# Smaller first transfers, a shared first normalisation and four projection buffers in an attention and feed-forward layer

## What was changed

Context 0 arrives in four transfers, each with a semaphore of its own, and token tile 0 between them. The query weights are laid out and loaded in two halves. The constant rows of the bias are issued by the sync engine in place of the scalar one, and with the mask's rows they stand ahead of token tiles 4 to 6 and context 1. Tiles 0 to 2 are normalised by ScalarE as x * rstd + shift, where shift is minus the mean times rstd, multiplied on GpSimd; their transposes and that of tile 3 go to four banks, copied by ScalarE (0 and 2) and VectorE (1 and 3). The first row scores of context 1 go to banks 6 and 7 in place of 0 and 1, and the wait for context 1's values stands behind them. The normalisation of tile 5 stands at the end of unit 3 in place of unit 4. `hn` has four buffers, two of them in the keys' tile.

```diff
@@ vector, start @@
+            def measure(t):
+                dve.wait_ge(x_in[t], 16)
+                dve.bn_stats(stats[:, t, :], x_sb[:, t, :]).then_inc(stats_done, 1)
+
+            def moments(t):
+                dve.wait_ge(stats_done, t + 1)
+                dve.bn_aggr(mv[:, t, :], stats[:, t, :]).then_inc(mv_done, 1)
+                dve.wait_ge(mv_done, t + 1)
+                dve.tensor_scalar(rstd[:, t:t + 1], mv[:, t, 1:2], LN_EPS, None, ALU.add).then_inc(var_done, 1)
+                if t < 3:
+                    dve.tensor_scalar(shift[:, t:t + 1], mv[:, t, 0:1], -1.0, None, ALU.mult).then_inc(less_mean, 1)
...
-            normalised(0, 3)
+            measure(0)
+            moments(0)
...
+            measure(3)
+            moments(3)
+            dve.wait_ge(rstd_done, 4)
+            dve.tensor_scalar(xn[:, 3, :], x_sb[:, 3, :], mv[:, 3, 0:1], rstd[:, 3:4], ALU.subtract, ALU.mult).then_inc(xn_done, 1)
+            for t in (1, 3):
+                dve.wait_ge(xt_done, t + 1)
+                dve.tensor_copy(xn_t[:, :, t * P:(t + 1) * P], bank[TOKEN_BANK[t]][:, :].rearrange("p (c n) -> p c n", c=KD)) \
+                    .then_inc(xt_moved, 1)
             normalised(4, NT - 1)
@@ gpsimd, start @@
                 pool.tensor_tensor(rstd[:, t:t + 1], rstd[:, t:t + 1], half_pow[:, :], ALU.pow).then_inc(rstd_done, 1)
+                if t < 3:
+                    pool.wait_ge(rstd_done, t + 1)
+                    pool.wait_ge(less_mean, t + 1)
+                    pool.tensor_tensor(shift[:, t:t + 1], shift[:, t:t + 1], rstd[:, t:t + 1], ALU.mult).then_inc(shift_done, 1)
...
-            pool.wait_ge(wq_in, 16)
+            pool.wait_ge(wq_in[1], 16)
@@ scalar, start @@
+            def normalise_first(t):
+                act.wait_ge(shift_done, t + 1)
+                act.activation(xn[:, t, :], x_sb[:, t, :], ACT.Identity, bias=shift[:, t:t + 1], scale=rstd[:, t:t + 1]) \
+                    .then_inc(xn_first, 1)
+
+            normalise_first(0)
             copy_keys(0, K_FIRST[0])
-            for g in range(G):
-                act.dma_start(k_bias[DH * g + 1:DH * g + AROWS, :], k_rows).then_inc(rows_in, 16)
-            for s in range(2):
-                act.dma_start(q_bias[:, s, :], q_rows).then_inc(rows_in, 16)
+            normalise_first(1)
+            normalise_first(2)
+            turned(0)
+            turned(2)
             copy_values(0, V_FIRST[0])
-            for t in range(4):
-                turned(t)
@@ sync @@
+            def load_first(c):
+                sp.dma_start(ctx_sb[:, 0, c, :], ctx_t[0][:, c * NKEY:(c + 1) * NKEY]).then_inc(first_in[c], 16)
+
             sp.dma_start(wk_sb[:, :, :], wk.rearrange("p (c n) -> p c n", c=KD)).then_inc(wk_in, 16)
-            load_ctx(0)
+            load_first(0)
+            load_first(1)
+            load_x(0)
+            load_first(2)
+            load_first(3)
+            load_x(1)
             sp.dma_start(wv_sb[:, :, :], wv.rearrange("p (c n) -> p c n", c=KD)).then_inc(wv_in, 16)
-            for t in range(4):
-                load_x(t)
-            sp.dma_start(wqo[:, :, :], wq.rearrange("p (c n) -> p c n", c=KD)).then_inc(wq_in, 16)
+            load_x(2)
+            load_x(3)
+            for h in range(2):
+                sp.dma_start(q_w[:, h, :, :], wq[:, h * KD * N // 2:(h + 1) * KD * N // 2].rearrange("p (c n) -> p c n", c=KD)) \
+                    .then_inc(wq_in[h], 16)
+            for g in range(G):
+                sp.dma_start(k_bias[DH * g + 1:DH * g + AROWS, :], k_rows).then_inc(rows_in, 16)
+            for s in range(2):
+                sp.dma_start(q_bias[:, s, :], q_rows).then_inc(rows_in, 16)
+            sp.wait_ge(mask_ready, 1)
+            for g in range(G):
+                sp.dma_start(k_bias[DH * g:DH * g + 1, :], mask_less[:, :]).then_inc(bias_in, 16)
             for t in range(4, NT):
                 load_x(t)
             load_ctx(1)
-            sp.wait_ge(mask_ready, 1)
-            for g in range(G):
-                sp.dma_start(k_bias[DH * g:DH * g + 1, :], mask_less[:, :]).then_inc(bias_in, 16)
@@ tensor, start @@
                 for c in range(KD):
+                    if b == 0:
+                        pe.wait_ge(first_in[c], 16)
                     last = pe.matmul(bank[at][:, 0:NKEY], wk_sb[:, c, :], ctx_sb[:, b % 2, c, :],
...
+        TOKEN_BANK = (4, 5, 2, 3, 4, 5, 4)
...
             def turn(t):
-                pe.wait_ge(xn_done, t + 1)
-                if t > 1:
-                    pe.wait_ge(xt_copied, t - 1)
+                if t < 3:
+                    pe.wait_ge(xn_first, t + 1)
+                else:
+                    pe.wait_ge(xn_done, t - 2)
+                if t == 6:
+                    pe.wait_ge(xt_copied, 3)
...
-            pe.wait_ge(wq_in, 16)
-            pe.wait_ge(xt_copied, 4)
+            pe.wait_ge(wq_in[0], 16)
+            pe.wait_ge(xt_copied, 2)
+            pe.wait_ge(xt_moved, 2)
             queries(0)
             queries(1)
...
             first_rows(0)
+            pe.wait_ge(wq_in[1], 16)
             queries(2)
...
             pe.wait_ge(k_copied, 2)
-            pe.wait_ge(v_copied, 2)
-            row_scores(1, 0, 0, B01)
+            row_scores(1, 0, 0, B67)
             row_scores(1, 0, 1, B23)
             queries(4)
+            pe.wait_ge(v_copied, 2)
@@ feed-forward, vector @@
-UNIT_NORMALISE = {2: 4, 4: 5, 8: 6}
+UNIT_NORMALISE = {2: 4, 8: 6}
...
                     quantize_rest(SUM_UNIT[n])
+                if n == 3:
+                    normalise(5)
                 if n > 1:
                     add_square(n - 2)
@@ projection @@
-        hn = wqo[:, 0:2, :]
+        k_flat = k_sb[:, :, :].rearrange("p s n -> p (s n)")
+        hn = (wqo[:, 0, :], wqo[:, 1, :], k_flat[:, 0:N], k_flat[:, N:2 * N])
...
-                if half and j > 1 and j % 2:
-                    dve.wait_ge(odd_lo, j // 2)
-                elif half and j > 1:
-                    dve.wait_ge(h_lo, KH + j // 2)
-                elif m > 1:
-                    dve.wait_ge(h_lo, m - 1)
-                dve.tensor_tensor(hn[:, m % 2, 0:HALF_N[half]], slots[half][j], bank[RMS_BANK[half]][:, 0:HALF_N[half]],
+                if half and j > 3 and j % 2:
+                    dve.wait_ge(odd_lo, j // 2 - 1)
+                elif half and j > 3:
+                    dve.wait_ge(h_lo, KH + j // 2 - 1)
+                elif m > 3:
+                    dve.wait_ge(h_lo, m - 3)
+                dve.tensor_tensor(hn[m % 4][:, 0:HALF_N[half]], slots[half][j], bank[RMS_BANK[half]][:, 0:HALF_N[half]],
```

More of the change, by code:

```diff
@@ L113, in layer @@
         rstd = sb("rstd", [P, NT], F32)
+        shift = sb("shift", [P, 3], F32)
         half_pow = sb("half_pow", [P, 1], F32)
@@ L141, in layer @@
         acc = (ffn_f32[:, 5 * N:5 * N + small], ffn_f32[:, 4 * N:5 * N])
-        hn = wqo[:, 0:2, :]
+        k_flat = k_sb[:, :, :].rearrange("p s n -> p (s n)")
+        hn = (wqo[:, 0, :], wqo[:, 1, :], k_flat[:, 0:N], k_flat[:, N:2 * N])
         y_sb = wqo[:, 2:4, :]
+        q_w = wqo[:, :, :].rearrange("p a b -> p (a b)").rearrange("p (h c n) -> p h c n", h=2, c=KD)
         diag = wk_sb[:, :, :]
@@ L166, in layer @@
         x_in = [sem(f"x_in{t}") for t in range(NT)]
-        id_in, wq_in, wo_in, wk_in, wv_in, gm_in, rows_in, mask_in, bias_in = (
-            sem(n) for n in ("id_in", "wq_in", "wo_in", "wk_in", "wv_in", "gm_in", "rows_in", "mask_in", "bias_in"))
+        id_in, wo_in, wk_in, wv_in, gm_in, rows_in, mask_in, bias_in = (
+            sem(n) for n in ("id_in", "wo_in", "wk_in", "wv_in", "gm_in", "rows_in", "mask_in", "bias_in"))
+        wq_in = [sem(f"wq_in{h}") for h in range(2)]
         ctx_in = [sem(f"ctx_in{s}") for s in range(2)]
+        first_in = [sem(f"first_in{c}") for c in range(KD)]
         w_in = [sem(f"w_in{i}") for i in range(KD + 1)]
@@ L175, in layer @@
                              "xn_done", "mask_ready"))
-        xt_done, xt_copied, q_done, q_copied, kt_done, k_copied, v_done, v_copied = (
-            sem(n) for n in ("xt_done", "xt_copied", "q_done", "q_copied", "kt_done", "k_copied", "v_done", "v_copied"))
+        less_mean, shift_done, xn_first = (sem(n) for n in ("less_mean", "shift_done", "xn_first"))
+        xt_done, xt_copied, xt_moved, q_done, q_copied, kt_done, k_copied, v_done, v_copied = (
+            sem(n) for n in ("xt_done", "xt_copied", "xt_moved", "q_done", "q_copied", "kt_done", "k_copied", "v_done", "v_copied"))
         mx_done, mx_read, max_h, max_split, mt_done, max_copied = (
@@ L319, in _ @@
                 pool.wait_ge(h_hi, KH + j + 1)
-                pool.tensor_tensor(low_of(1, j), hn[:, j % 2, 0:HALF_N[1]], high_of(1, j), ALU.subtract).then_inc(odd_lo, 1)
+                pool.tensor_tensor(low_of(1, j), hn[j % 4][:, 0:HALF_N[1]], high_of(1, j), ALU.subtract).then_inc(odd_lo, 1)
         @block.scalar
@@ L345, in turned @@
                 act.wait_ge(xt_done, t + 1)
```

(54 more changed lines are left out.)

## What the kernel has to compute

```python
x = x + attention(layernorm(x), ctx, ctx, mask, Wq, Wk, Wv, Wo)
# attention: Q = q @ Wq / sqrt(32); K = ctx @ Wk; V = ctx @ Wv
#   w = softmax(where(mask, Q K^T + slope * (k - q), lowest)); (w @ V) @ Wo
x = x + ffn(layernorm(x))
# ffn: gu = x @ ternary(w_gate_up).T; h = silu(gate) * up
#   hn = h * rsqrt(mean(h * h) + eps); hn @ ternary(w_proj).T
```

## Where the time went without the edit

| | before |
|---|---|
| median of 3 runs | 383.95 us (383.9 to 384.0) |
| the profiled execution | 384.75 us, span 382.7 us |
| mean granted clock | 0.996 |
| TensorE busy | 370.9 us, 97% |
| VectorE, ScalarE, GpSimd busy | 270.8, 163.8, 59.7 us |
| chain that ended last | TensorE 84%, VectorE 7%, ScalarE 3% |
| landing of the mask's rows in `k_bias`, from issue | 13.3 us (median of 4) |

### Its profile

The page is one execution under the profiler, slowest core; times in us unless marked ns, Lnnn a source line. Parts: engine busy times, 40 slices in busy tenths (PEclk is TensorE's granted clock), DMA queues, the critical chain, the costliest instruction groups (busy, mean ns, idle before and its releaser), DMA issues.

```text
span 382.7 us, 5843 instructions
## 1 busy us (share of the span) xinstructions
PE 370.9 (97%) x2304; PEld 179.9 (47%) x2304; DVE 270.8 (71%) x458; ACT 163.8 (43%) x240; POOL 59.7 (16%) x55
## 2 busy tenths in 40 slices
PE   8799999999999999999999999999999999999796
PEld 3555546353535444454334455565444444444242
DVE  2624544689797989888977479789978888878310
ACT  1222234364545555462706635367544355334100
POOL 0310200140405050505111100000010000124200
PEclk9899999999999999999999999999999999999999
DMA  8994399420202020000000000000000000001101
GB/s 304 287 205 87 90 205 199 140 82 1 83 2 81 2 83 1 2 2 1 2 1 2 1 2 2 0 2 0 2 1 0 2 0 3 0 27 37 47 27 55
DMA packets 8582, 19.77 MB, mean 52 GB/s; under 512 B 1727, under 2 KB 4159, under 8 KB 8299
## 3 DMA queue, kind: packets, MB, share of 16 engines
q1 hardware_dynamic: 4604, 12.52, 10.2%
q0 software_dynamic: 3152, 6.29, 9.0%
q10 hardware_dynamic: 799, 0.60, 0.7%
HBM read 23.78 MB, written 1.84 MB: 67 GB/s over the span
## 4 chain that ended last, share of the span: by engine, by line
PE 84%; DVE 7%; ACT 3%; POOL 2%; issue 2%; DMA 1%; SPq 0%; POOLq 0%; DVEq 0%
PE pair L1018 24%; PE pair L1048 8%; PE pair L754 7%; PE pair L819 6%; PE pair L767 6%; PE pair L798 6%; PE pair L740 5%; PE pair L747 5%; PE pair L806 5%; PE pair L779 3%; PE pair L813 3%; PE pair L763 3%; DVE row_max L509 2%; ACT e_sb L372 2%; PE pair L775 2%
## 5 line engine op out<-in xcount | busy, mean ns | idle before, releaser
L1018 PE MATMUL pair<-x2t,w_sb 128*128 128x384 f16 (+1 forms) x512 | 99.6, 352 | 0.0
L509 DVE TENSOR_REDUCE row_max<-pair 112x2 f32<-112x750 f32 x64 | 57.7, 934 | 30.6 <-PE pair L767 30.6
L1018 PEld LDWEIGHTS pair<-x2t,w_sb 128*128 128x128 bf16 x512 | 50.0, 98 | 47.8 <-issue 2.0
L372 ACT ACTIVATE e_sb<-pair 125x896 f32<-125x896 f32 x48 | 42.3, 917 | 17.1 <-PE pair L779 16.7
L767 PE MATMUL pair<-k_sb,q_all 32*112 32x375 f32 x256 | 33.0, 473 | 0.0
L448 ACT ACTIVATE ffn_f<-pair 128x384 f32<-128x384 f32 (+1 forms) x32 | 17.2, 538 | 31.4 <-PE pair L1018 31.3
L754 PE MATMUL pair<-xo_t,wqo 128*128 128x448 f32 x64 | 27.4, 576 | 0.8 <-ACT xo_t L346 0.8
L288 POOL TENSOR_TENSOR w_hat<-w_hat,w_sb 128x1024 bf16<-128x1024 bf16 x6 | 12.7, 2121 | 89.6 <-DVE row_max L509 89.6
L531 DVE RECIPROCAL rec<-pair 128x448 f32<-128x448 f32 x8 | 23.6, 2949 | 3.6 <-PE pair L806 3.6
L377 ACT ACTIVATE w2abs<-w_sb 128x1024 bf16<-128x1024 bf16 x24 | 25.3, 1055 | 0.6 <-DVE w_hat L545 0.6
L819 PE MATMUL pair<-wqo,xo_t 128*128 128x512 f32 x56 | 25.5, 598 | 0.0
(11 more groups left out here) (99 smaller groups left out, 500.5 us busy)
## 6 DMA issues: line engine op xcount, KB each, us to landing
ctx_sb<-ctx_t SPq DMA_DIRECT2D x8, 750.0 KB, 4.2
w_sb<-w_gu POOLq DMA_DIRECT2D x4, 1024.0 KB, 11.4
w_sb<-w_proj POOLq DMA_DIRECT2D x1, 2048.0 KB, 23.7
x_sb<-x SPq DMA_DIRECT2D x7, 256.0 KB, 5.8
out<-wqo SPq DMA_DIRECT2D x7, 256.0 KB, 2.0
wqo<-wq SPq DMA_DIRECT2D x1, 1024.0 KB, 7.9
wqo<-wo SPq DMA_DIRECT2D x1, 1024.0 KB, 5.6
q_bias<-max_sb SPq DMA_DIRECT2D x32, 1.8 KB
```

Source lines behind the costliest of these rows:

```text
L372: act.activation(e_v[:, c, 2 * p:2 * p + 2, :], pair[at][0:KC, :, 0:RS], ACT.Exp).then_inc(exp_done, 1)
L509: dve.tensor_reduce(row_max[:, 2 * p:2 * p + 2, r], pair[at][0:S, :, 0:NKEY], AX_X, ALU.max) \
L1018: last = pe.matmul(bank[to][:, 0:cols], w_gu_v[:, j, c, col:col + P], x2t[:, part, c, at:at + cols], start=(c == 0 and part == 0), stop=(c ...
```

## Forecast, written ahead of the run

The prediction took TensorE, busy for 97% of the span, to bound the kernel. Its terms 1.3 + 1.6 + 0.5 + 0.7 + 2.1 = 6.2 us off 383.95 gave 377.7 us, range 375.8 to 380.2.

## On the chip

The edit saved 1.6% of the run time.

| | before | after |
|---|---|---|
| median | 383.98 us (383.85 to 384.34, 6 runs) | 377.91 us (377.45 to 377.98, 6 runs) |
| ratio, 95% interval | | 0.9838 (0.9825 to 0.9850) |
| the profiled execution | 384.75 us, span 382.7 us | 377.95 us, span 376.1 us |
| TensorE busy | 370.9 us, 97% | 368.0 us, 98% |
| chain that ended last | TensorE 84%, VectorE 7%, ScalarE 3% | TensorE 93%, VectorE 2%, ScalarE 2% |

The account below looks back on a forecast made before the run.

Parts of the forecast that it names:

- the projection: Projection: four buffers end VectorE's 0.61 us wait for GpSimd once in a pair of chunks, winning back TensorE's 2.1 us idle.
- The wait for context 1's values: First scores of context 1: going to another pair of banks removes the wait for the values' copy, 0.52 us.
- the normalised tile 5: Ahead of the next unit's gating: normalising tile 5 there takes away most of a 0.81 us wait, counted 0.7.
- The gain ahead of the queries: Ahead of the first query projection: waits of 0.52, 0.62 and 0.78 us mostly go, 1.3 us of 1.9 counted.
- The clock step: First query projection: 3.9 us at clock 0.57 returns to full clock once the gaps go, 1.6 us; least certain.
- a danger: First scores: mask rows behind six more small transfers delay them about 5 us, bringing a second slow stretch, 386 us; slower 0.03.

## Looking back

### Why the prediction was right in its sum, and where its steps were not

The changed kernel takes 377.91 us in place of 383.98. The main cause of this 6.1 us is that TensorE waits less at the two ends of the kernel. In the projection that is 2.8 us, as four buffers let VectorE run ahead of GpSimd; with two buffers put back alone the kernel took 380.89 us. Up to the first scores of context 0 it is 2.6 us in the two profiles: the queries start 0.86 us earlier and take 1.7 us less, since 3.9 us of them ran at half clock in the profile before and none in the profile after. The wait for context 1's values (0.6) and that for the normalised tile 5 (0.8) make up most of the rest, and late token tiles take back 0.5. The first two of these were read from the two timelines and not tested alone.

The timed executions of the kernel before most likely did not have that slow stretch. All six took 383.85 to 384.34 us; the profiled one, which had it, took 384.75 us, and of 34 more executions of this kernel none with a mean clock under 1.0 took less than 384.55 us. At full clock the kernel before waits for the mask instead: with matmuls put into the gaps ahead of its queries, its first scores started at 23.00 us in place of 23.51. With 23.00 - 20.95 = 2.05 us for the start in place of 2.56, the steps of the two timelines add up to 6.04 us, an estimate, against 6.07 measured.

- **Direction, range and size were right**: 377.7 us was forecast. In part that is luck. The projection gave 0.7 us more than forecast, the stretch ahead of the queries gave 0.4 less, and late token tiles took 0.5. The 1.6 us named for the clock stand, by the estimate above, for 1.2 us in the timed executions (2.05 - 0.86), which is the wait for the mask and not a slow clock.
- **The projection was under-sized.** The prediction took 2.1 us from the busy time of a stretch (22.6 - 20.48). The starts of the same matmuls show 22.24 us before and 19.43 after, 2.81 us. With two buffers put back alone the kernel took 380.89 us, and this stretch 22.21 us. The busy time hid part of the idle time because the ends of matmuls, as the timeline has them, reach over the start of the next. The 16 query matmuls of the changed kernel are shown with 6.25 us from 14.77 us on, and the next matmul, which waits for nothing, starts 6.18 us after they do; the last pair ahead of tile 4 in the kernel before is shown with 0.60 us, and the next matmul starts 0.45 us after its start (358.65 - 358.20). The prediction's mechanism, VectorE's wait for GpSimd once in two chunks, was right.
- **The gain ahead of the queries was over-sized**: 1.3 us forecast, 0.86 seen. The stretch from the first transpose to the queries did shrink by 1.39 us, from 4.27 to 2.88, but it starts 0.53 us later. Keys and values wait 0.44 and 0.30 us for context 0's later pieces, which stand behind token tile 0, and for the value weights, which stand behind tiles 0 and 1. The prediction asked what the early tile 0 would bring and not what it would push back. With one transfer for context 0 and the old order, the changed kernel's queries start 0.45 us sooner.
- **The clock step had about the right number by luck, and its cause is not shown.** It held that the slow clock at the first queries (0.57 for 3.9 us) follows from the gaps ahead of them and would go with them, for 1.6 us. In the profiled executions the queries do fall from 7.95 to 6.25 us. But the kernel before ran at a mean clock of 1.0 in 12 of 17 executions on one chip and in 5 of 17 on another, and its profiled span with the slow queries, 382.7 us, was only 0.4 to 0.5 us above its medians at full clock, 382.3 and 382.2 us. The gaps do not always bring a slow stretch: with VectorE normalising alone in the changed kernel, and with nothing but the small transfers moved ahead in the kernel before, three such gaps of 2.0 us in all stood ahead of queries at full clock. In the second of these the slow stretch stood in the projection, behind three waits of 0.7 us. With matmuls put into the gaps 6 of 12 executions had a slow stretch at a place that no trace shows. What the runs do show: the changed kernel and two variants of it (two buffers; one transfer for context 0) had a mean clock of 0.998 or more in all 14 executions. They have one wait of 0.9 us ahead of the queries in place of three gaps, and the one with two buffers kept the three waits in the projection. That several short waits in a row make a slow stretch likelier fits most of this and is not shown; what sets it off stays open. The Trainium skill, "TensorE: Matmul & The Clock Gate", section "What's actually happening", says that the window in which the gate judges activity runs freely and is not reset when a kernel starts, so that the place of the transition differs between runs. Executions of one kernel with and without a slow stretch fit that and do not prove it.
- **A step that the prediction lacked, and that carried it:** whoever reaches the first scores sooner meets the bias. When the queries of the kernel before ran at full clock (with matmuls put into the gaps), its first scores waited 1.15 us, and the last mask transfer landed no earlier than 22.9 us. So of the 1.7 us that a full clock gives, only 0.55 was kept there, and earlier queries alone could have gained nothing. With bias and mask moved ahead in the kernel before, that wait was gone, and three executions at full clock had spans of 381.3 to 381.5 us against 382.1 to 382.6 of five without the move. The change issues bias and mask ahead of token tiles 4 to 6 and context 1; with those put first again in the changed kernel, the first scores waited until 23.11 us in place of 20.95, and the kernel took 379.73 us. The prediction named this reordering only as a danger, since the mask now stands behind six more small issues. It left out that 1.5 MB stand behind the mask instead of ahead of it. The mask took 6.8 us to land in place of 13.3 (medians), in time.
- **The other price of that order was not foreseen**: VectorE can begin token tile 4 only at 19.27 us in place of 14.05, reads the first maxima late, and 0.5 us goes at the second row scores. In the profile of the two-buffer variant, where tile 4's statistics began at 18.59 us, that wait was not there; so this loss seems to hang on 0.7 us of a transfer.
- **The waits for context 1's values and for the normalised tile 5** went as forecast: 0.5 and 0.7 us were named, 0.59 and 0.83 seen in the timelines.

### What to carry to other kernels

Before counting what an earlier start gives, list what the work behind it still waits for, with the landing time of each: the next to come may be a transfer of a few kilobytes that stands behind a megabyte of others. When a slow clock or a gap hides such a wait, taking away the one uncovers the other, and both have to be mended to keep either. To size idle time between short matmuls in a timeline like this, subtract the starts of the same matmuls in two places rather than summing busy time.

### What the hardware showed that was not expected

- A stretch of some 4 us at half the clock (a granted 0.54 to 0.60, near 1.2 GHz against 2.4) came in some executions of one program on one chip and not in others, as their mean clocks of 0.996 and 1.0 tell. It stood at 15.6 us in the profile of the kernel before and at 356.5 us in that of the same kernel with its small transfers moved ahead. A median over executions then mixes two kinds; comparing those with a mean clock of 1.0, three against five, brought out 0.8 us that the ratio, 0.9988 (0.9972 to 1.0004), left undecided.
- The name behind a wait does not rule out another: two waits were put down to the query rows, while the last mask transfer landed no earlier than 22.9 us (scores from 23.00) in one kernel and no earlier than 23.0 us (scores from 23.11) in the other.
